# One decoder kernel, one core: the scan's products with B given to GpSimd, and the splitting of the cross weights moved to earlier stages

## The chip, the cores and the metric

The kernel runs as one program on one core of a Trainium2 chip. The metric is the device time of one execution in microseconds, median over runs. The engines are named as the profile names them: PE (TensorE), DVE (VectorE), ACT (ScalarE), POOL (GpSimd), SP (the queue that issues transfers). Each engine works through its own instructions strictly in program order and waits on semaphores where the program says so.

## What is computed

Two pre-norm decoder layers on x of shape (8, 128, 256): causal attention, a long convolution with a gate, a feed-forward block with quantised weights, then a selective scan, a cross attention with fp8-rounded weights, and a mixture of experts. The part around which the change turns is the scan, with 256 channels, 16 states and 1024 positions (8 batches of 128):

```python
dA = jnp.exp(jnp.einsum('bld,dn->bldn', dt, A))
dBx = jnp.einsum('bld,bln,bld->bldn', dt, B, x)
def step(h, inp):
    dA_t, dBx_t, C_t = inp
    h = dA_t * h + dBx_t
    y_t = jnp.einsum('bdn,bn->bd', h, C_t)
    return (h, y_t)
```

The other part is a preparation of weights for the cross attention: each weight matrix is scaled by a factor that comes from its sum of squares, and written as the sum of two 16-bit halves (high and low).

## The kernel before

Stages follow one another: attention, convolution, feed-forward (`ffn`), scan, cross attention, experts. Channels are laid on 128 partitions in two chunks (c = 0, 1).

**Scan.** The loop has 32 steps, i = 2n + c, for 16 states n and 2 channel chunks c; a step works on 128 x 1024 numbers. In one step:

- ACT makes dA(i) = exp(dt * A) (L1024), into one of two buffers, when scan i-2 is over.
- PE spreads row n of B over 128 partitions into PSUM banks 0 and 1 (`spread`, L1050), and the row of C into banks 2 and 3.
- DVE multiplies dtx = dt * x by the B in PSUM to dBx(i) (L975), runs the recurrence `tensor_tensor_scan` (L979) over dA(i) and dBx(i), and multiplies the states by C in PSUM, "read" (L984).
- PE adds read(i) up in PSUM by a product with the identity (`accumulate`, L1058).

PE's own order in the loop is: `accumulate(2n)`, `spread(n+1)` of B, `spread(n+1)` of C, `accumulate(2n+1)`. `accumulate(i)` waits for read(i). Buffers dBx, dA, state and read are double.

**Splitting.** `Projections` (called `w`) holds 26 chunks of 128 x 1024 weights. To split one, ACT scales it (L1241) into one of two scratch tiles and casts the high half (L1243), and POOL subtracts (L1249) to get the low half. ACT may be at most two chunks ahead of POOL. All 26 stand in the scan loop, one behind each of the steps 0 to 25.

**What comes before the splitting.** Within the attention loop over batches b, DVE takes means over heads of eight weight tiles (`mean`, L1196 and L1197), ACT takes sums of squares (`square`, L1182), and POOL subtracts the means (`centre`, L1206), spread over b = 1 to 6 by the table `beside`. The sums are totalled and turned into factors at the start of the scan stage (`total_pool`, `total_vector`, `root`).

**Attention loop.** For batch b, DVE does add(b-1), divide(b,0), shift(b+1,0), divide(b,1), statistics, the means, rotate(b+2), shift(b+1,1). ACT does turned_o(b-1), turned_p(b,0), exponential(b,1), turned_qk(b+1), turned_p(b,1), exponential(b+1,0), the squares, values(b+2). rotate ends with an addition of two SBUF tiles (L277). The convolution starts with a wait on `w.squared`, since the tile XN is scratch for the squares.

**Feed-forward.** 16 half-steps u: ACT does a Silu (L783) and a sum of squares (L789), DVE a product (L722) and, every other u, a rounding (L712, L714), POOL a product with the norm's weight (L865).

## Time and profile before

| | |
|---|---|
| median of 3 runs | 1294.21 us (1289.71 to 1295.01) |
| profiled execution, its own time | 1295.41 us |
| its span, first to last instruction | 1293.6 us |
| scan loop in that span | 354.5 to 507 us |
| attention in that span | 15 to 165 us |
| busy in the span | PE 79%, DVE 70%, ACT 47%, POOL 35% |

A busy share is an average over stages that have different limits; which engine sets the pace has to be read in each stage by itself. The page's chain follows the work that ended last back from the last instruction, at each step to what released it. Rows of a timeline give the start and the duration in us, the engine, the line, the operation, and in brackets how long the engine was idle before and what it waited for.

### The profile page before, as it was taken

Reading aid. Unit: us, or ns where it says so; the run is one execution under the profiler, and the core shown is the slowest. Engines: PE = TensorE matmul, PEld = TensorE weight load, DVE = VectorE, ACT = ScalarE, POOL = GpSimd, SP = SyncE. Lnnn points to the kernel's source line nnn. Section 1 sums busy time; section 2 is a strip of 40 time slices with the busy share of each in tenths; the row PEclk is TensorE's granted clock in tenths of the full one; section 3 lists DMA queues with packets and bytes.
Section 4 is the critical chain, followed back from the end, with each engine's and each line's share of the span. In section 5 each row is a group of like instructions: output and inputs, shape, how many; then the busy total and the mean of one; then the engine's idle time right before and its main releaser. Section 6 shows DMA issues by size and latency. Waiting matters only on the chain.

```text
span 1293.6 us, 15285 instructions
## 1 busy us (share of the span) xinstructions
PE 1026.7 (79%) x5194; PEld 639.5 (49%) x5204; DVE 902.1 (70%) x1501; ACT 607.4 (47%) x1457; POOL 448.1 (35%) x247
## 2 busy tenths in 40 slices
PE   5998876365556766477878899899887799999998
PEld 3777732124122222245556566666655465555555
DVE  4567689887699998887887877676888444333222
ACT  2444461065566651365566667777566223111111
POOL 0012244050076640256666645445554422000000
PEclk9879789777778787699999999999998899999999
DMA  9500000401000000000000062000003000000000
GB/s 339 220 1 1 1 0 0 133 15 26 0 1 1 0 0 1 1 1 1 1 1 2 1 159 66 2 1 2 1 1 115 1 1 1 1 17 1 1 1 17
DMA packets 23773, 36.56 MB, mean 28 GB/s; under 512 B 3584, under 2 KB 19904, under 8 KB 22592
## 3 DMA queue, kind: packets, MB, share of 16 engines
q1 hardware_dynamic: 23696, 35.58, 8.4%
q8 instruction: 42, 0.69, 0.2%
q14 instruction: 35, 0.29, 0.1%
HBM read 34.53 MB, written 1.05 MB: 28 GB/s over the span
## 4 chain that ended last, share of the span: by engine, by line
PE 37%; DVE 22%; ACT 10%; issue 8%; POOL 1%; DVEq 0%; ACTq 0%; POOLq 0%
PE ps L2150 12%; PE ps L2174 8%; DVE arena L979 6%; PE ps L1725 3%; DVE arena L975 3%; PE ps L1709 3%; ACT arena L1024 3%; PE ps L1699 2%; PE ps L1692 2%; ACT arena L2004 2%; DVE arena L1831 2%; PE ps L1738 2%; DVE arena L1825 2%; PE ps L2162 1%; PE ps L1717 1%
## 5 line engine op out<-in xcount | busy, mean ns | idle before, releaser
L2198 DVE TENSOR_TENSOR arena<-arena,ps 128x512 f32<-128x512 f32 (+1 forms) x56 | 38.5, 687 | 151.3 <-ACT arena L2238 151.3
L2238 ACT ACTIVATE arena<-ps,arena 128x512 f32<-128x512 f32 (+1 forms) x56 | 38.4, 687 | 167.5 <-PE ps L2150 167.5
L1058 PE MATMUL ps<-arena,ident 128*128 128x512 f32 x128 | 83.9, 791 | 37.6 <-DVE arena L984 37.6
L1995 ACT ACTIVATE arena<-ps,arena 128x512 f32<-128x512 f32 x96 | 68.1, 775 | 88.3 <-PE ps L1699 88.0
L2174 PE MATMUL ps<-wide,arena 128*128 128x256 f32 (+1 forms) x448 | 106.2, 380 | 0.0
L2066 POOL TENSOR_TENSOR arena<-arena 128x1024 f32<-128x1024 bf16 x32 | 67.9, 2122 | 107.8 <-DVE arena L1638 107.8
L2077 POOL TENSOR_TENSOR arena<-arena 128x12 f32<-128x12 f32 x32 | 73.1, 2283 | 91.9 <-DVE arena L1836 91.7
L2004 ACT ACTIVATE arena<-ps,arena 128x128 f32<-128x128 f32 x256 | 91.1, 383 | 22.8 <-DVE arena L1816 22.8
L2150 PE MATMUL ps<-XT,wide 128*128 128x512 f16 (+1 forms) x384 | 93.3, 380 | 0.6 <-DVE X L1866 0.6
L2174 PEld LDWEIGHTS ps<-wide,arena 128*128 128x128 f32 (+1 forms) x448 | 84.9, 190 | 17.7 <-issue 1.6
L1717 PE MATMUL ps<-ident,arena 128*128 128x128 f32 x256 | 44.0, 297 | 56.1 <-DVE arena L1825 55.7
L1816 DVE TENSOR_REDUCE arena<-ps 128x4 f32<-128x512 f32 x64 | 43.9, 691 | 52.0 <-PE ps L1709 52.0
L1692 PE MATMUL ps<-wide,arena 128*128 128x512 f16 x256 | 65.8, 393 | 17.2 <-POOL arena L2062 10.4
L1841 DVE TENSOR_TENSOR arena<-ps,arena 128x512 f32<-128x512 f32 x96 | 60.3, 683 | 27.5 <-POOL arena L2077 27.5
L979 DVE TENSOR_TENSOR_SCAN arena<-arena 128x1024 f32<-128x1024 f32 x32 | 74.8, 2338 | 1.1
L1738 PE MATMUL ps<-side,arena 128*128 128x256 f16 x512 | 70.2, 284 | 5.8 <-POOL arena L2071 5.8
L1709 PEld LDWEIGHTS ps<-arena 128*128 128x128 f32 x512 | 67.2, 192 | 10.2 <-ACT arena L1995 1.2
L1825 DVE TENSOR_TENSOR arena<-arena 128x512 f32<-128x512 f32 x64 | 68.6, 1072 | 2.2
L2071 POOL TENSOR_TENSOR arena<-arena 128x1024 bf16<-128x1024 f32 x32 | 69.2, 2161 | 2.5
L1709 PE MATMUL ps<-arena 128*128 128x128 f32 x512 | 67.4, 275 | 0.6 <-ACT arena L1995 0.6
L1058 PEld LDWEIGHTS ps<-arena,ident 128*128 128x128 f32 x128 | 28.4, 234 | 79.9 <-DVE arena L984 55.4
L1717 PEld LDWEIGHTS ps<-ident,arena 128*128 128x128 f32 x256 | 28.5, 147 | 79.6 <-DVE arena L1825 79.5
(319 smaller groups left out, 2439.2 us busy)
## 6 DMA issues: line engine op xcount, KB each, us to landing
side<-in_wproj SPq DMA_DIRECT2D x1, 4096.0 KB, 14.2
wide<-in_w_down SPq DMA_DIRECT2D x1, 3584.0 KB, 12.7
wide<-in_w_gate SPq DMA_DIRECT2D x2, 1728.0 KB, 12.1
side<-in_w_up SPq DMA_DIRECT2D x3, 1024.0 KB, 9.3
arena<-in_taps SPq DMA_DIRECT2D x1, 2048.0 KB, 15.7
wide<-in_wq SPq DMA_DIRECT2D x1, 2048.0 KB, 10.6
wide<-in_wqx SPq DMA_DIRECT2D x1, 2048.0 KB, 16.0
wide<-in_w_kv_x SPq DMA_DIRECT2D x1, 2048.0 KB, 24.0
```

Of the source, the lines that this page charges most:

```text
L979: dve.tensor_tensor_scan(state[i % 2], dA[i % 2], dBx[i % 2], 0.0, ALU.mult, ALU.add).then_inc(state_ready, 1)
L1058: last = pe.matmul(ps[:, 4 + 2 * c + j, :], k.ident[:, :], read[i % 2][:, 512 * j:512 * j + 512], start=(n == 0), stop=(n == NST - 1), ski ...
L1692: last = pe.matmul(ps[:, bank, :], x[:, c * S:(c + 1) * S], rhs, start=(i == 0), stop=(i == len(steps) - 1))
L1709: last = pe.matmul(ps[:, 4 + t, i * P:(i + 1) * P], tt[:, MAXB + h, :], tt[:, h // 2, :], start=(i == 0), stop=True, skip_group_check=True)
L1717: last = pe.transpose(ps[:, 4 + t, i * P:(i + 1) * P], p[t][:, i, :], k.ident[:, :])
L1738: last = pe.matmul(ps[:, 7, 0:D], cq[g % 2][:, i, :], w.parts(k.side, ((2 * path + half) * QH + i) * D)[part][:, 0:D], start=(half == 0 an ...
L1825: dve.tensor_tensor(p[t], p[t], rden[:, t, :].unsqueeze(2).broadcast_to([P, MAXB, S]), ALU.mult).then_inc(pn_ready, 1)
L2004: last = act.activation(p[t][:, i, :], ps[:, 4 + t, i * P:(i + 1) * P], ACT.Exp, bias=mx[:, t, i:i + 1], accum_out=den[:, t, i:i + 1])
L2071: pool.tensor_tensor(flat(cq[g % 2]), flat(cs), flat(cm), ALU.subtract).then_inc(cq_ready, 1)
L2077: pool.tensor_tensor(rs, var, minus_half, ALU.pow).then_inc(rs_ready, 1)
L2150: last = pe.matmul(ps[0:m, 2 * up + n % 2, :], y[:, c, :], x[:, c, :], start=(t == 0), stop=(t == len(steps) - 1))
L2174: last = pe.matmul(ps[:, 6 + b // 2, b % 2 * D:(b % 2 + 1) * D], hid[n % 2][0:m, b * S:(b + 1) * S], down[0:m, j, :], start=(j == 0 and b ...
```

## The change

**Scan.** ACT copies the spread B of state n from PSUM to SBUF (`take_b`), into the tiles that held the rows of B and C. POOL makes dBx from that copy for 28 of the 32 steps; for steps 3, 11, 19 and 27 (`MINE`) DVE still makes it from PSUM. On ACT `take_b(n+1)` stands behind the exponential of step 2n and ahead of that of step 2n+1. PE's order is as before; `spread` of B for n+1 now waits for `take_b(n)`. The waits on POOL's product i are: the copy of B for n, and the end of scan i-2.

**Splitting.** Of the 26 chunks 12 are split in the attention loop (three each at b = 4, 5, 6, 7), 6 in the feed-forward block (u = 5, 7, 9, 11, 13, 15) and 8 in the scan (steps 4, 7, 10, ..., 25). So that the factors are there in time, the means and squares are moved to b = 1 to 3 (the squares of the last four tiles to b = 5 and 6), and totals, roots and ranges are done in three parts. POOL's queue in attention becomes: total, root (a power on POOL in place of ACT's square root), the eight `centre`, the twelve subtractions. `ranges` stands on DVE behind rotate(5). The convolution now waits for the twelfth split.

```diff
@@ -218,7 +218,12 @@
     w = k.proj
-    beside = {1: [0], 2: [1], 3: [2], 4: [3], 5: [4, 5], 6: [6, 7]}
+    beside = {1: [0, 1], 2: [2, 3, 4], 3: [5, 6, 7]}
+    squares = {1: [0, 1, 2], 2: [3, 4, 5, 6, 7], 5: [8, 9], 6: [10, 11]}
+    splits = {4: [0, 1, 2], 5: [3, 4, 5], 6: [6, 7, 8], 7: [9, 10, 11]}
+    halves = [junk_half for junk_half in (k.XN[:, 0:B // 2, :], k.XN[:, B // 2:, :])]
+    unsplit = [t.rearrange("p b d -> p (b d)") for t in halves]
+    late = k.arena[:, 15360:17408]
@@ -316,8 +321,12 @@
                 w.mean(dve, link, i)
+            if b == 3:
+                w.total_vector(dve, link, 0)
...
                 rotate(b + 2)
+            if b == 3:
+                w.ranges(dve, link, 0)
@@ -371,10 +380,12 @@
                 exponential(b + 1, 0)
-            for i in beside.get(b, ()):
-                w.square(act, i, junk)
+            for i in squares.get(b, ()):
+                w.square(act, i, junk if i < 8 else late)
...
                 values(b + 2)
+            for i in splits.get(b, ()):
+                w.split_scalar(act, i, unsplit[i % 2])
@@ -475,8 +486,13 @@
     def gpsimd(pool, link):
+        link(pool.memset(w.minus_half[:, :], -0.5))
+        w.total_pool(pool, 0)
+        w.root(pool, 0)
...
             w.centre(pool, i)
+        for i in range(w.EARLY):
+            w.split_pool(pool, i, unsplit[i % 2])
@@ -550,9 +566,12 @@
     def gpsimd(pool, link):
+        w.total_pool(pool, 1)
...
         for h in range(NHC):
+            if h == 1:
+                w.root(pool, 1)
@@ -561,8 +580,9 @@
         dve.memset(ones, 1.0).then_inc(ones_ready, 1)
-        dve.wait_ge(w.squared, 8)
+        dve.wait_ge(w.split, w.EARLY)
         k.norm_vector(dve, link, 2, early=B - 1)
+        w.total_vector(dve, link, 1)
@@ -596,6 +616,7 @@
                 dve.reciprocal(w_inv[:, :], k.wmean[:, :]).then_inc(inv_ready, 1)
+                w.ranges(dve, link, 1)
@@ -616,9 +637,6 @@
             act.activation(raw[n], raw[n], ACT.Copy, bias=-ROUND).then_inc(rounded, 1)
-        for i in range(8, 12):
-            w.square(act, i, junk)
@@ -797,6 +818,9 @@
                 square(u - 1)
+            if u in split_at:
+                i = w.EARLY + split_at.index(u)
+                w.split_scalar(act, i, unsplit[i % 2])
@@ -863,6 +887,9 @@
             pool.tensor_tensor(h[u // 2][:, half], raw[u % 3], lnw[:, half], ALU.mult).then_inc(h_ready, 1)
+            if u in split_at:
+                i = w.EARLY + split_at.index(u)
+                w.split_pool(pool, i, unsplit[i % 2])
@@ -891,6 +918,7 @@
...
+    split_at = range(4, 28, 3)
@@ -934,8 +971,9 @@
         k.norm_vector(dve, link, 4)
-        w.total_vector(dve, link)
-        dve.wait_ge(decay_exp, 1)
+        w.total_vector(dve, link, 2)
+        w.ranges(dve, link, 2)
@@ -953,27 +991,30 @@
...
             dve.wait_ge(dt_ready, c + 1)
-            link(dve.tensor_tensor(dtx[:, c, :], dt[:, c, :], k.XT[:, c, :], ALU.mult))
+            dve.tensor_tensor(dtx[:, c, :], dt[:, c, :], k.XT[:, c, :], ALU.mult).then_inc(dtx_ready, 1)
...
         for i, (n, c) in enumerate(STEPS):
-            dve.wait_ge(b_psum, n + 1)
-            wait(dve, state_ready, i - 1)
-            dve.tensor_tensor(dBx[i % 2], dtx[:, c, :], banks(0), ALU.mult).then_inc(dBx_ready, 1)
-            dve.wait_ge(dBx_ready, i + 1)
+            if i in MINE:
+                dve.wait_ge(b_psum, n + 1)
+                wait(dve, state_ready, i - 1)
+                dve.tensor_tensor(dBx[i % 2], dtx[:, c, :], banks(0), ALU.mult).then_inc(mine_ready, 1)
+                dve.wait_ge(mine_ready, MINE.index(i) + 1)
+            else:
+                dve.wait_ge(dBx_ready, theirs(i))
@@ -999,10 +1040,10 @@
         k.norm_scalar(act, 4)
-        w.root(act)
+        act.wait_ge(w.split, w.MIDDLE)
...
-        act.activation(decay, decay, ACT.Exp).then_inc(decay_exp, 1)
@@ -1016,6 +1057,13 @@
             act.activation(tmp[c], tmp[c], ACT.Ln, bias=1.0).then_inc(dt_log, 1)
+        def take_b(n):
+            act.wait_ge(b_psum, n + 1)
...
+            wait(act, dBx_ready, theirs(KC * (n - 1) - 1))
+            act.copy(spread_b[n % 2], banks(0)).then_inc(b_taken, 1)
...
+        take_b(0)
@@ -1024,8 +1072,11 @@
                            scale=decay[:, c, n:n + 1]).then_inc(dA_ready, 1)
-            if i < len(w.chunks):
-                w.split_scalar(act, i, unsplit[i % 2])
+            if c == 0 and n + 1 < NST:
+                take_b(n + 1)
+            if i in split_at:
+                j = w.MIDDLE + split_at.index(i)
+                w.split_scalar(act, j, unsplit[j % 2])
@@ -1037,15 +1088,19 @@
...
             last.then_inc(dt_psum, 1)
-        def spread(n, rows, bank, done, free):
-
-            wait(pe, free, KC * n)
+        def spread(n, rows, bank, done):
...
+            if bank:
+                wait(pe, read_ready, KC * n)
+            else:
+                wait(pe, b_taken, n)
+                wait(pe, mine_ready, sum(i < KC * n for i in MINE))
@@ -1059,18 +1114,18 @@
...
             if n + 1 < NST:
-                spread(n + 1, b_parts, 0, b_psum, dBx_ready)
-                spread(n + 1, c_parts, 2, c_psum, read_ready)
+                spread(n + 1, b_parts, 0, b_psum)
+                spread(n + 1, c_parts, 2, c_psum)
@@ -1081,9 +1136,17 @@
     def gpsimd(pool, link):
-        w.total_pool(pool)
-        for i in range(len(w.chunks)):
-            w.split_pool(pool, i, unsplit[i % 2])
+        w.total_pool(pool, 2)
+        w.root(pool, 2)
+        for i, (n, c) in enumerate(STEPS):
+            if i not in MINE:
+                pool.wait_ge(dtx_ready, min(i, 1) + 1)
+                pool.wait_ge(b_taken, n + 1)
+                wait(pool, state_ready, i - 1)
+                pool.tensor_tensor(dBx[i % 2], dtx[:, c, :], spread_b[n % 2], ALU.mult).then_inc(dBx_ready, 1)
+            if i in split_at:
+                j = w.MIDDLE + split_at.index(i)
+                w.split_pool(pool, j, unsplit[j % 2])
@@ -1099,6 +1162,7 @@
     RANGE = 60000.0
+    EARLY, MIDDLE = 12, 18
@@ -1206,36 +1269,54 @@
-    def total_pool(self, pool):
-        pool.wait_ge(self.squared, 16)
-        pool.partition_all_reduce(self.norm2_all[:, :], self.norm2[:, :], P,
+    PARTS = ((0, 8, 0, 4), (8, 12, 4, 6), (12, 16, 6, 7))
...
+    def total_pool(self, pool, part):
+        lo, hi, _, _ = self.PARTS[part]
+        pool.wait_ge(self.squared, hi)
+        pool.partition_all_reduce(self.norm2_all[:, lo:hi], self.norm2[:, lo:hi], P,
...
-    def total_vector(self, dve, link):
-        dve.wait_ge(self.summed, 1)
-        n2 = self.norm2_all[:, 0:12].rearrange("p (m c) -> p m c", c=KC)
-        dve.tensor_tensor(self.total[:, 0:6], n2[:, :, 0], n2[:, :, 1], ALU.add)
-        link(dve.tensor_reduce(self.total[:, 6:7], self.norm2_all[:, 12:16], AX.X, ALU.add))
-        link(dve.tensor_tensor(self.total[:, 0:4], self.total[:, 0:4], self.w_scale[:, :], ALU.mult))
-        link(dve.tensor_tensor(self.total[:, 0:4], self.total[:, 0:4], self.w_scale[:, :], ALU.mult))
-        link(dve.tensor_scalar(self.total[:, :], self.total[:, :], 1e-30, None, ALU.max))
-        dve.sem_inc(self.totalled, 1)
-        dve.wait_ge(self.rooted, 1)
-        link(dve.reciprocal(self.ranged[:, :], self.total[:, :]))
-        link(dve.tensor_scalar(self.ranged[:, :], self.ranged[:, :], self.RANGE, None, ALU.mult))
+    def total_vector(self, dve, link, part):
+        lo, hi, m0, m1 = self.PARTS[part]
+        t = self.total[:, m0:m1]
+        dve.wait_ge(self.summed, 2 * part + 1)
+        link(dve.tensor_reduce(t, self.norm2_all[:, lo:hi].rearrange("p (m c) -> p m c", m=m1 - m0), AX.X, ALU.add))
+        if part == 0:
+            link(dve.tensor_tensor(t, t, self.w_scale[:, :], ALU.mult))
+            link(dve.tensor_tensor(t, t, self.w_scale[:, :], ALU.mult))
+        dve.tensor_scalar(t, t, 1e-30, None, ALU.max).then_inc(self.totalled, 1)
...
+    def root(self, pool, part):
+        _, _, m0, m1 = self.PARTS[part]
+        pool.wait_ge(self.totalled, 2 * part + 1)
+        pool.tensor_tensor(self.ranged[:, m0:m1], self.total[:, m0:m1], self.minus_half[:, 0:m1 - m0],
+                           ALU.pow).then_inc(self.summed, 1)
...
+    def ranges(self, dve, link, part):
+        _, _, m0, m1 = self.PARTS[part]
+        dve.wait_ge(self.summed, 2 * part + 2)
+        if part:
+            dve.tensor_scalar(self.ranged[:, m0:m1], self.ranged[:, m0:m1], self.RANGE, None,
+                              ALU.mult).then_inc(self.totalled, 1)
+            return
+        link(dve.tensor_scalar(self.ranged[:, m0:m1], self.ranged[:, m0:m1], self.RANGE, None, ALU.mult))
         for c in range(KC):
-            link(dve.tensor_tensor(self.factor[:, c, :], self.in_scale[:, c, :], self.w_scale[:, :], ALU.mult))
-            link(dve.tensor_tensor(self.factor[:, c, :], self.factor[:, c, :], self.ranged[:, 0:4], ALU.mult))
-        dve.sem_inc(self.factors_ready, 1)
-
-    def root(self, act):
-        act.wait_ge(self.totalled, 1)
-        act.activation(self.total[:, :], self.total[:, :], ACT.Sqrt).then_inc(self.rooted, 1)
+            last = dve.tensor_tensor(self.factor[:, c, :], self.in_scale[:, c, :], self.w_scale[:, :], ALU.mult)
+        link(last)
+        for c in range(KC):
+            last = dve.tensor_tensor(self.factor[:, c, :], self.factor[:, c, :], self.ranged[:, 0:4], ALU.mult)
+        last.then_inc(self.totalled, 1)
...
         if i == 0:
-            act.wait_ge(self.factors_ready, 1)
+            act.wait_ge(self.totalled, 2)
+            act.wait_ge(self.centred, 6)
+        if i == self.EARLY:
+            act.wait_ge(self.totalled, 4)
             act.wait_ge(self.centred, 8)
+        if i == self.MIDDLE:
+            act.wait_ge(self.totalled, 6)
...
         act.mul(tmp, tensor[:, at:at + self.SPLIT], scale).then_inc(self.scaled, 1)
```

## Rows read from the trace of the kernel before

**Rows 1.** Page, the chain that ended last, by line, whole span.

```profile
PE ps L2150 12%; PE ps L2174 8%; DVE arena L979 6%; PE ps L1725 3%; DVE arena L975 3%; PE ps L1709 3%; ACT arena L1024 3%; PE ps L1699 2%; PE ps L1692 2%; ACT arena L2004 2%; DVE arena L1831 2%; PE ps L1738 2%; DVE arena L1825 2%; PE ps L2162 1%; PE ps L1717 1%
```

**Rows 2.** Windows by stage: the scan loop; columns are named in its head.

```profile
core 0: us, PE busy (x) PEld busy (x) DVE busy (x) ACT busy (x) POOL busy (x), PEclk, DMA share, GB/s
...
354.50:507.00 152.50, 97.84 (x185) 33.24 (x185) 150.28 (x98) 89.41 (x83) 83.67 (x26) 0.79 0.00 0
```

**Rows 3.** Timeline of one step of the scan loop, all engines, 416 to 420 us.

```profile
414.77 3.26 POOL L1249 TENSOR_TENSOR wide<-XN,wide 128x1024 f16<-128x1024 f32 x1 [1.44 <-ACT wide L1243]
416.14 1.14 ACT L1024 ACTIVATE arena<-arena 128x1016 f32<-128x1016 f32 x1 [1.45 <-DVE arena L979]
416.14 1.22 DVE L984 TENSOR_TENSOR arena<-arena,ps 128x1024 f32<-128x1024 f32 x1
417.19 1.13 ACT L1241 ACTIVATE arena<-wide,ranged 128x1024 f32<-128x1024 f32 x1
417.27 1.21 DVE L975 TENSOR_TENSOR arena<-arena,ps 128x1024 f32<-128x1024 f32 x1
...
417.41 2.41 PE L1058 MATMUL ps<-arena,ident 128*128 128x512 f32 x4 [2.38 <-DVE arena L984]
...
418.35 1.04 ACT L1243 CAST wide<-arena 128x1024 f16<-128x1024 f32 x1
418.52 2.29 DVE L979 TENSOR_TENSOR_SCAN arena<-arena 128x1024 f32<-128x1024 f32 x1
```

**Rows 4.** Timeline, first step of the scan loop, POOL and DVE.

```profile
355.31 2.13 POOL L1249 TENSOR_TENSOR wide<-arena,wide 128x1024 f16<-128x1024 f32 x1 [45.34 <-ACT wide L1243]
355.80 3.77 DVE L979 TENSOR_TENSOR_SCAN arena<-arena 128x1024 f32<-128x1024 f32 x1
```

**Rows 5.** Groups of instructions by line: PE's accumulate and spread.

```profile
L1058 PE MATMUL ps<-arena,ident 128*128 128x512 f32 x128 | 83.9, 791 | 37.6 <-DVE arena L984 37.6
...
L1050 PE MATMUL ps<-arena 80*128 80x512 bf16 x64 | 24.1, 464 | 27.8 <-DVE arena L984 20.2 <-ACT arena L1018 7.6
```

**Rows 6.** Timeline of PE in the scan loop: the slowest and the quickest accumulate and spread.

```profile
360.88 3.63 PE L1058 MATMUL ps<-arena,ident 128*128 128x512 f32 x4 [9.50 <-DVE arena L984]
...
403.28 0.61 PE L1050 MATMUL ps<-arena 80*128 80x512 bf16 x2 [0.72 <-DVE arena L984]
403.72 1.88 PE L1058 MATMUL ps<-arena,ident 128*128 128x512 f32 x4
...
411.00 1.06 PE L1050 MATMUL ps<-arena 80*128 80x512 bf16 x2
```

**Rows 7.** Timeline of POOL's centring in attention, products of 2048 and of 1024 (two).

```profile
61.83 3.60 POOL L1206 TENSOR_TENSOR wide<-wide,head_mean 128x2048 f32<-128x2048 f32 x1 [61.39 <-DVE head_mean L1197]
...
131.14 3.90 POOL L1206 TENSOR_TENSOR wide<-wide,head_mean 128x1024 f32<-128x1024 f32 x2 [13.09 <-DVE head_mean L1197]
```

**Rows 8.** Timeline of DVE in attention: rotate's last line, and means.

```profile
48.64 0.69 DVE L277 TENSOR_TENSOR arena<-arena 128x512 f32<-128x512 f32 x1
...
59.28 2.25 DVE L1196 TENSOR_REDUCE head_mean<-wide 128x16 f32<-128x2048 f32 x1
...
63.04 2.95 DVE L277 TENSOR_TENSOR arena<-arena 128x512 f32<-128x512 f32 x1
```

**Rows 9.** Timeline of ACT in attention: square, copy from PSUM, next exponential.

```profile
111.99 1.99 ACT L1182 ACTIVATE XN<-wide,in_scale 128x2048 f32<-128x2048 f32 x1
...
115.83 1.01 ACT L352 COPY arena<-ps 128x1024 f32<-128x1024 f32 x1 [0.50 <-PE ps L424]
121.02 1.06 ACT L347 ACTIVATE arena<-arena 128x1024 f32<-128x1024 f32 x1 [4.18 <-DVE arena L286]
```

**Rows 10.** Groups by line in the feed-forward block: ACT, and POOL's product.

```profile
L783 ACT ACTIVATE arena<-ps,arena 128x512 f32<-128x512 f32 x15 | 10.2, 681 | 0.9 <-PE ps L829 0.9
L789 ACT ACTIVATE arena<-arena 128x512 bf16<-128x512 f32 x16 | 10.1, 629 | 0.4 <-DVE arena L722 0.3
...
L865 POOL TENSOR_TENSOR arena<-arena 128x512 f32<-128x512 f32 x15 | 19.2, 1280 | 43.2 <-DMA arena<-in_ln_ffn 31.9 <-DVE arena L722 11.3
```

More of the change, by code:

```diff
@@ L672, in ffn @@
     gate, up, down = k.ternary
+    w = k.proj
+    unsplit = [k.XT[:, c, :] for c in range(KC)]
+    split_at = (5, 7, 9, 11, 13, 15)
     lnw_loaded = k.sem("ff_lnw_loaded")
@@ L916, in scan @@
     dBx_ready = k.sem("sc_dBx_ready")
+    mine_ready = k.sem("sc_mine_ready")
+    dtx_ready = k.sem("sc_dtx_ready")
+    b_taken = k.sem("sc_b_taken")
     state_ready = k.sem("sc_state_ready")
@@ L921, in scan, with theirs @@
     STEPS = [(n, c) for n in range(NST) for c in range(KC)]
+    MINE = (3, 11, 19, 27)
+    spread_b = [b_rows, c_rows]
+    def theirs(i):
+        return sum(j not in MINE for j in range(i + 1))
     def banks(i):
@@ L954, in cut @@
             dve.sem_inc(parts_ready, 1)
-        cut(b_rows, b_parts, 2)
+        cut(b_rows, b_parts, 3)
         for c in range(KC):
@@ L1001, in scalar @@
         k.norm_scalar(act, 4)
-        w.root(act)
+        act.wait_ge(w.split, w.MIDDLE)
         k.turn_scalar(act, 2)
         act.wait_ge(w_loaded, 96)
-        act.activation(decay, decay, ACT.Exp).then_inc(decay_exp, 1)
+        act.activation(decay, decay, ACT.Exp).then_inc(low_ready, 1)
         act.wait_ge(low_psum, 1)
@@ L1060, in accumulate @@
             last.then_inc(summed, 1)
-        pe.wait_ge(low_ready, 3)
+        pe.wait_ge(low_ready, 4)
         pe.wait_ge(parts_ready, 1)
-        spread(0, b_parts, 0, b_psum, dBx_ready)
+        spread(0, b_parts, 0, b_psum)
         pe.wait_ge(parts_ready, 2)
@@ L1067, in tensor @@
         pe.wait_ge(dt_relu, 2)
-        spread(0, c_parts, 2, c_psum, read_ready)
+        spread(0, c_parts, 2, c_psum)
         for n in range(NST):
```

10 lines of the change are left out of this document (5 added, 5 removed).

## The prediction, written before the changed kernel was run

> **What bounds the kernel now.** I read the page first, then the windows by stage, then the timeline of the two places that the change touches. In the chain [rows 1] the reader sees that the scan is one of several stages that count: its recurrence (L979) is the largest DVE line, and the product that the change takes from DVE (L975) has 3% of the span. The scan loop by itself [rows 2] has DVE busy for 150.28 of 152.50 us: DVE sets its pace. One step [rows 3] takes 4.71 us: 2.29 us of scan, 1.22 of read and 1.21 of product, with nothing between. ACT and POOL are behind that: the ACT row waited 1.45 us for the scan's end, and the exponential (1.14), the scaling (1.13) and the cast (1.04) are done 0.9 us after the next scan starts.
>
> Two more things in these rows decide the case. First, a POOL operation and a scan don't run beside each other. The first split [rows 4] ran alone from 355.31 to 357.44, and the scan that came at 355.80 took 3.77 us in place of 2.29, until 2.13 us after that split's end. The other way round [rows 3], the POOL row that came at 414.77, within a scan that ended at about 416.1 (the read starts there), ended at 418.03, 1.9 us after the scan, so it took 3.26 us. The read and the product, with one input in PSUM, ran at 1.22 and 1.21 us beside it. Today each split just fits into the 2.42 us of those two. Second, ACT works in order, so what stands ahead of an exponential delays it.
>
> **The scan loop after, step by step.** Taking L975 from 28 steps would by itself give 28 x 1.21 = 34 us. But `take_b(n+1)` stands on ACT ahead of the exponential of step 2n+1. It waits for `spread(n+1)` of B, which stands on PE behind `accumulate(2n)`, and that waits for read(2n). Before, the same spread was needed only one product later, after scan 2n+1, so the way over PE was hidden. Now scan 2n+1 can't start before this has run, one after the other, counted from the end of scan 2n:
>
> - read(2n) 1.22 us [rows 3];
> - accumulate(2n): 83.9 us over 32 accumulates is 2.62; between 1.88 and 3.63 [rows 5, 6];
> - spread: 24.1 us over 32 pairs is 0.75; between 0.61 and 1.06 [rows 5, 6];
> - the copy of 128x1024 from PSUM, 1.01 [rows 9];
> - then two things at once: the exponential, 1.14, and POOL's product 2n+2, which has waited for this copy only (scan 2n is over). The trace has no product of two 1024-wide f32 tiles on POOL; the nearest are the centring's, 3.90 for two of 1024, so 1.95 each [rows 7], and the lone split, 2.13 [rows 4]. I take 2.0. It gets to SBUF ahead of the scan, so the scan waits for the 2.0;
> - hand-overs between engines: 0.05 from read to PE, 0.03 to 0.08 for the others, as between neighbouring rows of [rows 3]; five, 0.3.
>
> That is 7.9 us. Then scan 2n+1, 2.29; at its end POOL starts product 2n+3 (2.1 with its hand-over), which outlasts read(2n+1), so scan 2n+2 starts 2.1 after; and that scan, 2.29. An ordinary pair takes 14.6 us where it took 9.42: 5.2 more, 15 times (the last state copies no B), **+77**. The four steps of `MINE` have no POOL product, and the four products behind the even splits come late; there scan 2n starts 0.85 earlier: 8 x 0.85, **-7**. DVE's own product in `MINE` lies in the stall and costs nothing; if the stall went, it would cost 1.21.
>
> The eight splits. At steps 4, 10, 16 and 22 ACT's scaling and cast (2.1) stand between `take_b` and the exponential of the odd step, and on POOL the subtraction (2.0) stands ahead of product 2n+1 (2.0), for which the scan waits: 4 x 6.2, **+25**. At steps 7, 13, 19 and 25 scan 2n+1 goes first; then POOL does subtraction, product 2n+2 and product 2n+3 before scan 2n+2 gets its turn: about 3.0 each, **+12**. Scan loop: 77 - 7 + 25 + 12 = **+107**. With the quick accumulate and spread it is 15 x 0.9 less (+94), with the slow ones 15 x 1.3 more (+127); a product of 2.13 adds 5. The granted clock was 0.79 in this loop [rows 2], so both levels occur; with longer gaps on PE the slow end is as likely as the quick one, and I keep the mean.
>
> **Attention.** Means and squares are the same instructions as before, earlier. At b = 1 to 3 DVE has 2.4 (two means in place of one, 2.25 and a small operation each [rows 8]), 3.7 and 1.6 us more (a mean of a tile half as wide counted as half); at b = 4 to 6 it has as much less. While POOL waits for the totals, rotate's L277 isn't held up by a `centre`: today that makes 2.95 of 0.69 [rows 8], about 2 us a batch, so 5.7 less in b = 1 to 3. New at b = 3: five small totals (0.9), and `ranges`, three linked groups of small operations with two SBUF inputs or in tensor_scalar form. POOL has then begun eight `centre` in a row, four of them 3.60 [rows 7]; each group waits for one, as L277 does: 3 x 3.6 = 10.8, bounded below by 3.6 if the groups slip through together. The power of `root` is hidden behind rotate(5); uncovered it would cost what a POOL instruction takes here, some 2. Behind POOL's wait for the sums stand all its `centre` and subtractions; the first to wait for those is ACT's first split at b = 4, and since `ranges` holds DVE while POOL centres, that wait is paid already. Together b = 1 to 3: 7.7 - 5.7 + 0.9 + 10.8, **+14**.
>
> The splits put 3 x 2.15 = 6.5 us on ACT in each of b = 4 to 7, between exponential(b+1,0) and turned_o(b), and b = 5 and 6 get two squares of 2.1 to 2.2 [rows 9] as well. What ACT has free there is its wait of 4.18 us before exponential(b+1,1) and the old square's 2.2, together 6.4 [rows 9]; of these 2.4 go with the mean and 2.3 with the held-up L277, so 1.7 stay. At b = 4, 6.5 against 1.7 makes 4.8 and DVE gives back 4.7: 0. At b = 5, 10.8 against 1.7 is 9.1, less 3.3 given back: 6. At b = 6 there is no rotate to hide behind: 8. The late turned_p(b,0) also puts its mix on PE ahead of the next turn: 1.9 in three batches, 6. At b = 7 the splits delay turned_o(7), and the convolution waits for the last subtraction: 3. I take **+35** (14 + 23, rounded down), between +15 (ranges slips through, PE's part hidden) and +42.
>
> **Feed-forward.** A batch of two half-steps keeps ACT for 2 x (0.68 + 0.63 + 0.19) and a copy, 3.4 us, and POOL for 2 x 1.28 [rows 10], in a period of 4.1 (POOL's 19.2 busy and 11.3 of waiting for DVE's L722 over 15 half-steps are 2.03 each). A split adds 2.15 on ACT and 2.0 on POOL: 5.5 and 4.6, so ACT sets the pace, 1.4 more in five batches; the sixth split, at u = 15, stands ahead of the last square and costs its 2.15 and part of its subtraction: **+10**, between 4 and 14. Totals in the convolution and before the scan loop are a handful of operations of 0.2 us while PE works: 0; if uncovered, 1 each. No transfer is moved, and SP's queue stays as it is.
>
> **The sum.** 107 + 35 + 10 = 152. The profiled execution took 1295.4, so 1447; it lies 1.2 over the median of the runs, so **1446 us**. A measurement of this kernel can tell about 0.5%, 6.5 us.
>
> **Rivals.**
>
> 1. *The port alone* (7%). If the copy of B came in time after all, the scans and POOL's operations would still have to take turns: 28 x 4.4, 4 x 4.71 and 8 x 2.0 are 158 against 151, +7, and with attention and feed-forward 1346. Against it speaks the order on ACT and PE, which leaves the copy no way to come earlier. The Trainium skill, page "SBUF — State Buffer", section "Who interferes with whom", has the rule: a DVE instruction with two SBUF inputs and a GpSimd instruction that reads SBUF exclude each other, and whoever comes second waits for the whole of the other. By that rule the trace agrees: 3.77 in place of 2.29. It speaks against this change by itself: what leaves DVE comes back as waiting.
> 2. *DVE's pace* (4%, the other side). If POOL's products ran beside the scans, as L984 and L975 run beside L1249, and `take_b` ended inside the 1.45 us that ACT waits today (3.57 where no split stands), a step would be 3.55 and the loop 33 us shorter: 1261 with the earlier stages covered, 1294 with 33 us of them. From a copy that ends over 1.45 us after scan 2n, it is lost.
> 3. *The splits find cover* (15%). Attention and feed-forward cost nothing, as ACT is busy 47% overall; only the scan grows: 1401. For it speaks the means' neutral sum; against it ACT's 1.7 us of room.
> 4. *PE at its slow level throughout* (16%). Longer gaps, accumulates of 3.63: +127, attention +42: 1473.
>
> My forecast has 58%, with a range of its own from 1420 to 1465. The range to hold the time 8 times in 10 reaches over rivals 3 and 4: 1390 to 1480. Rival 2 gives faster 2% and same 2%; everything else is slower, 96%.
>
> **What would show it.** Right: in the scan loop ACT's copy waits for PE in each pair; the gap between read(2n) and scan 2n+1 is some 5 to 7 us; DVE's busy time there falls to about 118 us while the loop grows to about 260; some L979 rows show 4.3 and more, since they wait within the instruction; in attention some small operations of `ranges` last over 3 us, and ACT's splits stand in a row of 6.5 us in b = 4 to 7. Wrong: a pair under 10 us; copies of B that end before read(2n) does; a loop that shrinks. What would make the number wrong with the mechanism right: a POOL product much under 2.0 us, a PE clock at one end, or another order in which POOL and DVE get their turns.

## The result, and the profile after

The changed kernel takes **1469.5 us** (median of 4 runs, 1464.8 to 1472.7) against 1293.5 us for the kernel before in the runs beside it: 1.136 times as long, 95% interval 1.132 to 1.140. The forecast was 1446 us, 1390 to 1480, slower with 96%: the sign and that range held, the sum was 23 us short, and the time lies just above the narrower range of 1420 to 1465 that the forecast gave its own account. Line numbers from here on are those of the changed kernel, and in rows of a run those of that run, which differ by a few lines; the changed kernel's scan is L1020, its read L1025, GpSimd's product L1146, ACT's copy of the row L1064.

The chain that ended last, by line: GpSimd's product has come in and the scan has lost share [rows 1].

```profile
PE ps L2231 10%; PE ps L2255 7%; DVE arena L1020 3%; PE ps L1806 3%; POOL arena L1146 3%; PE ps L1790 2%; PE ps L442 2%; PE ps L1773 2%; DVE arena L1912 2%; PE ps L1113 2%; PE ps L1780 2%; ACT arena L2085 2%; PE ps L405 2%; PE ps L1819 2%; DVE arena L603 1%
```

Where the time went can be cut out of the two traces at DVE's last rows of each stage (last addition to X in attention, convolution and feed-forward, first scan, last read):

| us | before | after | change | forecast |
|---|---|---|---|---|
| attention (from 15.0) | 150.0 | 200.1 | +50.1 | +35 |
| convolution | 80.1 | 89.0 | +8.9 | 0 |
| feed-forward | 71.0 | 85.7 | +14.7 | +10 |
| preparation of the scan | 39.7 | 37.0 | -2.7 | 0 |
| scan loop | 151.0 | 260.5 | +109.5 | +107 |
| all behind it | 786.8 | 783.6 | -3.2 | 0 |

One trace doesn't fix every stage to the microsecond. Attention is the same code in the changed kernel and in runs 1 to 5 and 7 below, and took 192.0 to 200.1 us in their traces; most of that spread lies ahead of the second addition to X. The convolution, by contrast, took 88.9 or 89.0 us in each of the seven traces that have it as the change made it.

The windows of attention and of the scan loop show the loop longer by over 100 us, with every engine busy for a smaller share of it than in [rows 2], and TensorE's granted clock lower in both: 0.65 in the loop against 0.79, 0.68 in attention against 0.82. The kernel before, attention:

```profile
15.00:165.00 150.00, 133.69 (x840) 104.44 (x848) 92.46 (x134) 61.18 (x74) 22.01 (x8) 0.82 0.24 92
```

The changed kernel, attention and loop:

```profile
core 0: us, PE busy (x) PEld busy (x) DVE busy (x) ACT busy (x) POOL busy (x), PEclk, DMA share, GB/s
15.00:216.00 201.00, 156.81 (x840) 125.56 (x848) 98.62 (x146) 92.92 (x107) 49.71 (x22) 0.68 0.18 69
...
422.50:687.50 265.00, 115.96 (x185) 41.92 (x186) 149.51 (x73) 67.04 (x65) 86.99 (x36) 0.65 0.00 0
```

The first pair of steps, as a timeline (weight loads left out), answers to [rows 3]:

```profile
429.16 1.22 DVE L1025 TENSOR_TENSOR arena<-arena,ps 128x1024 f32<-128x1024 f32 x1
430.43 3.78 PE L1113 MATMUL ps<-arena,ident 128*128 128x512 f32 x4 [8.55 <-DVE arena L1025]
434.01 1.00 PE L1105 MATMUL ps<-arena 80*128 80x512 bf16 x2
435.05 1.01 ACT L1064 COPY arena<-ps 128x1024 f32<-128x1024 f32 x1 [10.93 <-PE ps L1105]
435.95 2.17 ACT L1072 ACTIVATE arena<-arena 128x1016 f32<-128x1016 f32 x2
436.19 2.36 POOL L1146 TENSOR_TENSOR arena<-arena 128x1024 f32<-128x1024 f32 x1 [4.92 <-ACT arena L1064]
437.20 3.49 DVE L1020 TENSOR_TENSOR_SCAN arena<-arena 128x1024 f32<-128x1024 f32 x1 [6.82 <-ACT arena L1072]
```

The reader is to follow one hand-over to the next: the read of the even step ends, PE accumulates (3.78 us), spreads B (1.00), ACT copies the row (1.01), and only then do ACT's exponential and GpSimd's product start. The odd scan, free since 430.4, starts 6.82 us later. It shows 3.49 us, not 2.29, because GpSimd's product runs until 438.55: DVE waits inside the instruction. Over the loop, by line:

```profile
L1020 DVE TENSOR_TENSOR_SCAN arena<-arena 128x1024 f32<-128x1024 f32 x32 | 102.3, 3198 | 114.4 <-ACT arena L1072 47.9 <-POOL arena L1146 46.3 <-issue 20.1
L1146 POOL TENSOR_TENSOR arena<-arena 128x1024 f32<-128x1024 f32 x28 | 70.4, 2524 | 94.0 <-ACT arena L1064 58.7 <-DVE arena L1006 26.0 <-DVE arena L1020 9.3
L1113 PE MATMUL ps<-arena,ident 128*128 128x512 f32 x126 | 97.1, 924 | 28.5 <-DVE arena L1025 28.5
L1064 ACT COPY arena<-ps 128x1024 f32<-128x1024 f32 x15 | 15.2, 1012 | 188.0 <-PE ps L1105 188.0
```

All 15 copies in the loop waited for PE's spread. ACT stood idle for 188.0 us ahead of them in sum, 12.5 each; that is not the loss, since ACT would have been idle for part of it anyway.

### The profile page after: what moved, and what is told of

Same layout as the page of the kernel before. It is cut to its first block, busy times and chain, and to the rows that moved or that the text cites. A ratio compares the mean times of both kernels' runs of the same rounds, so it can differ in the third digit from the quotient of the medians.

```text
span 1470.9 us, 15349 instructions
## 1 busy us (share of the span) xinstructions
PE 1069.2 (73%) x5194; PEld 670.8 (46%) x5204; DVE 905.2 (62%) x1477; ACT 620.1 (42%) x1472; POOL 493.2 (34%) x281
## 4 chain that ended last, share of the span: by engine, by line
PE 44%; DVE 21%; issue 20%; ACT 9%; POOL 5%; DMA 0%; DVEq 0%; ACTq 0%; SPq 0%; POOLq 0%
PE ps L2231 10%; PE ps L2255 7%; DVE arena L1020 3%; PE ps L1806 3%; POOL arena L1146 3%; PE ps L1790 2%; PE ps L442 2%; PE ps L1773 2%; DVE arena L1912 2%; PE ps L1113 2%; PE ps L1780 2%; ACT arena L2085 2%; PE ps L405 2%; PE ps L1819 2%; DVE arena L603 1%
## 5 line engine op out<-in xcount | busy, mean ns | idle before, releaser
L1020 DVE TENSOR_TENSOR_SCAN arena<-arena 128x1024 f32<-128x1024 f32 x32 | 102.3, 3198 | 114.4 <-ACT arena L1072 47.9
L1105 PE MATMUL ps<-arena 80*128 80x512 bf16 x64 | 27.2, 519 | 128.8 <-DVE arena L1025 121.2
L1113 PE MATMUL ps<-arena,ident 128*128 128x512 f32 x128 | 97.9, 919 | 28.5 <-DVE arena L1025 28.5
L1146 POOL TENSOR_TENSOR arena<-arena 128x1024 f32<-128x1024 f32 x28 | 70.4, 2524 | 94.0 <-ACT arena L1064 58.7
L1064 ACT COPY arena<-ps 128x1024 f32<-128x1024 f32 x16 | 16.2, 1011 | 188.0 <-PE ps L1105 188.0
L1113 PEld LDWEIGHTS ps<-arena,ident 128*128 128x128 f32 x128 | 37.0, 298 | 83.6 <-DVE arena L1025 47.2
L1105 PEld LDWEIGHTS ps<-arena 80*128 80x128 bf16 x64 | 5.7, 112 | 150.3 <-DVE arena L1025 129.5
## 6 DMA issues: line engine op xcount, KB each, us to landing
wide<-in_w_down SPq DMA_DIRECT2D x1, 3584.0 KB, 12.7
```

Source lines behind the costliest of these rows:

```text
L1020: dve.tensor_tensor_scan(state[i % 2], dA[i % 2], dBx[i % 2], 0.0, ALU.mult, ALU.add).then_inc(state_ready, 1)
L1113: last = pe.matmul(ps[:, 4 + 2 * c + j, :], k.ident[:, :], read[i % 2][:, 512 * j:512 * j + 512], start=(n == 0), stop=(n == NST - 1), ski ...
L1146: pool.tensor_tensor(dBx[i % 2], dtx[:, c, :], spread_b[n % 2], ALU.mult).then_inc(dBx_ready, 1)
```

## The experiments

Two theories of the loop went in. *Queue*: the copy stands ahead of the odd exponential on ACT and behind the accumulate on PE, as the forecast had it. *Port*: scan and product exclude each other, and that alone is the loss. For the earlier stages the theories stand in the expectations. Each run is compared with the kernel before on the same chip (medians 1293.0 to 1295.1).

**1. PE's order.** The spread of B goes ahead of the accumulate of the even step.

```diff
+            if n + 1 < NST:
+                spread(n + 1, b_parts, 0, b_psum)
             accumulate(2 * n)
             if n + 1 < NST:
-                spread(n + 1, b_parts, 0, b_psum)
                 spread(n + 1, c_parts, 2, c_psum)
```

> One edit to the changed kernel: PE spreads the next state's B ahead of accumulate(2n) in place of behind it. The queue theory (the loop grew because the exponential of the odd step stands on ACT behind a copy that waits for PE's accumulate): the copy no longer waits for read(2n); what is left of the stall is PE's own backlog of the accumulate before, 2 to 3 us a pair, so the loop goes from 260 to 200 to 215 us and the time from 1469 to about 1415 (1405 to 1430). The port theory (the loop grew because scans and GpSimd's products exclude each other): the same operations still take turns, the time stays within 10 us of 1469.

Measured: 1420.1 us, 1.097 (1.094 to 1.101); loop 208.5 us, 52.0 less.

**2. ACT's order.** The copy goes behind the odd exponential.

```diff
-            if c == 0 and n + 1 < NST:
+            if c == 1 and n + 1 < NST:
                 take_b(n + 1)
```

> One edit to the changed kernel: on ACT the copy of the next B stands behind the exponential of the odd step in place of ahead of it; PE's order is as in the changed kernel. The queue theory: scan 2n+1 follows read(2n) at once; the copy, still late, now delays only GpSimd's product 2n+2, so the loop goes from 260 to 195 to 215 us and the time to about 1412 (1400 to 1428). The port theory: no change, within 10 us of 1469.

Measured: 1421.6 us, 1.099 (1.095 to 1.103), 10 us above the value and inside its range; loop 212.4 us, 48.1 less.

**3. Both.**

> Both edits together: B's spread ahead of accumulate(2n), and the copy behind the odd exponential. The queue theory: no scan waits for ACT or PE any more; what is left is the turn-taking of 32 scans of 2.3 us, 28 products of 2.35 and 8 splits of 2.1, some 160 to 175 us with the four steps of DVE, so the loop is still longer than the 151 us of the kernel before, and the time is about 1380 (1370 to 1392). The port theory: within 10 us of 1469. If scans and products could overlap, the loop would fall to about 120 us and the time to 1330.

Measured: 1377.7 us, 1.064 (1.059 to 1.069); loop 168.9 us. The two orders were worth 91.6 of the loop's 109.5 us. What is left lies with GpSimd, as the lines of the loop show: the scans still show 3.20 us, 0.91 more than an undisturbed one, which is 29 us of taking turns over 32 scans; outside themselves they wait only 22.9 us, nearly all of it for a product that GpSimd hasn't finished.

```profile
L1020 DVE TENSOR_TENSOR_SCAN arena<-arena 128x1024 f32<-128x1024 f32 x32 | 102.5, 3204 | 22.9 <-POOL arena L1147 22.7
...
L1147 POOL TENSOR_TENSOR arena<-arena 128x1024 f32<-128x1024 f32 x28 | 78.3, 2809 | 66.8 <-DVE arena L1006 26.3 <-DVE arena L1020 25.5 <-ACT arena L1064 14.9
```

**4. No product on GpSimd.** All 32 on DVE from PSUM, no copy; the splits stay where the change put them. This prices the moves by themselves.

```diff
-    MINE = (3, 11, 19, 27)
+    MINE = tuple(range(32))
...
+        dve.wait_ge(dtx_ready, 2)
         for i, (n, c) in enumerate(STEPS):
...
-        take_b(0)
...
-            if c == 0 and n + 1 < NST:
-                take_b(n + 1)
...
-                wait(pe, b_taken, n)
```

> The changed kernel with all 32 products on DVE from PSUM again, and no copy of B on ACT; the splitting stays moved (12 in attention, 6 in feed-forward, 8 in the scan). This prices the moves alone. By the stages of the two traces (attention 50, convolution 9, feed-forward 15 longer, the rest 6 shorter): the loop is back at 151 us, the time is 1293 + 68, about 1361 (1353 to 1370). If the earlier stages had grown only because of something in the scan, it would come back to 1294.

Measured: 1360.5 us, 1.052 (1.048 to 1.057); loop 149.7 us, every scan 2.29 us. So without any change to the products the kernel is 67.5 us slower; by the stages of the trace 66.8 us of it lie ahead of the scan loop. Having 18 splits fewer in the loop saves it 1.3 us: DVE's pace had hidden them.

**5. Half and half.** Run 3 with the even products on DVE.

```diff
-    MINE = (3, 11, 19, 27)
+    MINE = tuple(range(0, 32, 2))
...
             if i in MINE:
-                dve.wait_ge(b_psum, n + 1)
+                dve.wait_ge(b_taken, n + 1)
```

> Both orders of the run before (spread of B ahead of the accumulate, ACT's copy behind the odd exponential) stay; in addition DVE makes the product of every even step itself from PSUM once ACT has copied the row (16 products on DVE, 16 on GpSimd). Port theory (what is left of the loop after the two orders, 169 us, is scan and GpSimd product taking turns: L1020 still 3.20 us on average against 2.29 alone): 12 turns fewer, loop 143 to 148 us, 1354 us (1348 to 1362). Rival (DVE's own work is what is left): 12 more products of about 1.15 us on DVE, loop about 183 us, 1391 us.

Measured: 1353.1 us, 1.046 (1.041 to 1.051); loop 143.6 us. Twelve more products on DVE made the loop 25.3 us shorter, so DVE's own work was not what remained in run 3. How much of it was the turns and how much the wait for finished products isn't parted by this run, which has fewer of both. The loop is also 6.1 us below run 4's, which has as many splits in it, and 7.4 below that of the kernel before: with the orders put right, the loop gains when GpSimd takes half the products. In the scan's line the waiting is down to a mean of 0.38 us (2.666 less 2.29):

```profile
L1020 DVE TENSOR_TENSOR_SCAN arena<-arena 128x1024 f32<-128x1024 f32 x32 | 85.3, 2666 | 2.4 <-POOL arena L1147 1.9
```

**6 to 8. The earlier stages, each on run 4.** Run 6: `ranges` ahead of the rotation at b = 3, GpSimd's centring behind it.

```diff
             if b == 3:
                 w.total_vector(dve, link, 0)
+            if b == 3:
+                w.ranges(dve, link, 0)
             if b + 2 < B:
                 rotate(b + 2)
-            if b == 3:
-                w.ranges(dve, link, 0)
...
+        pool.wait_ge(w.totalled, 2)
         for i in range(len(w.centring)):
             w.centre(pool, i)
```

> On the kernel with all products on DVE (1360.5): in attention DVE's five small operations that make the splits' factors stand ahead of the rotation of batch 5, and GpSimd's centring starts behind them. Port theory (three of the five took 3.5 to 3.6 us each because each one waited for a whole centring operation): 10.8 us less, about 2.5 us more for waiting on GpSimd's power, 1352 us (1349 to 1356). Rival (attention after is set by PE at its lower clock or by ACT's splits): 1360 us (1357 to 1364).

Measured: 1347.8 us, 1.041 (1.037 to 1.046): 12.7 less than run 4 and 1.2 below the range that was expected. Of attention's 12.2 us less, 10.8 are in the batch with `ranges` (from one addition to X to the next, 32.3 us in run 4, 21.5 here); the new wait, put at 2.5, was shorter. The timeline at b = 3, first in the changed kernel, then in run 6:

```profile
107.03 22.16 POOL L1269 TENSOR_TENSOR wide<-wide,head_mean 128x2048 f32<-128x2048 f32 x8
107.19 3.99 DVE L282 TENSOR_TENSOR arena<-arena 128x512 f32<-128x512 f32 x1
111.11 3.57 DVE L1303 TENSOR_SCALAR ranged<-ranged 128x4 f32<-128x4 f32 x1
114.71 3.60 DVE L1305 TENSOR_TENSOR factor<-in_scale,w_scale 128x4 f32<-128x4 f32 x2
118.34 3.53 DVE L1308 TENSOR_TENSOR factor<-factor,ranged 128x4 f32<-128x4 f32 x2
```

```profile
103.02 0.17 DVE L1301 TENSOR_SCALAR ranged<-ranged 128x4 f32<-128x4 f32 x1 [1.19 <-POOL ranged L1291]
103.22 0.24 DVE L1303 TENSOR_TENSOR factor<-in_scale,w_scale 128x4 f32<-128x4 f32 x2
103.49 0.24 DVE L1306 TENSOR_TENSOR factor<-factor,ranged 128x4 f32<-128x4 f32 x2
```

Three rows of one or two operations on four columns took 3.5 to 3.6 us each beside the centring, and 0.17 to 0.24 ahead of it, for 1.19 us of waiting for GpSimd's power.

Run 7: the second all-reduce and its power go from the head of the convolution to its end, DVE's part into the feed-forward stage.

```diff
     def gpsimd(pool, link):
-        w.total_pool(pool, 1)
         pool.wait_ge(k.ctx_loaded, 48)
...
+        w.total_pool(pool, 1)
+        w.root(pool, 1)
```

> On the kernel with all products on DVE (1360.5): GpSimd's second all-reduce and its power are moved from the head of the convolution to behind its last product, DVE's part of them to the feed-forward stage. Theory (the all-reduce keeps GpSimd from the first products for about 6 us ahead of it and 7 us behind it, so that PE's first matmul comes late): convolution 7 to 8 us shorter, 1353 us (1350 to 1356). Rival (the convolution is longer because PE enters it at its lower clock): 1360 us (1357 to 1364).

Measured: 1352.7 us, 1.045 (1.040 to 1.050): 7.8 less, the convolution back at its 80.1 us. GpSimd at the head of the convolution in the kernel before, where X was done at 165.0, then GpSimd and PE in the changed kernel, where it was done at 215.1 (timelines):

```profile
165.22 4.12 POOL L559 TENSOR_TENSOR arena<-side 128x512 f32<-128x512 f32 x4 [14.69 <-DVEq L325]
...
220.71 0.44 POOL L1277 PARTITION_ALL_REDUCE norm_all<-norm  x1 [6.23 <-issue]
228.16 2.03 POOL L578 TENSOR_TENSOR arena<-side 128x512 f32<-128x512 f32 x2 [7.00 <-issue]
229.33 2.04 PE L648 MATMUL ps<-arena 128*128 128x512 f32 x2 [8.57 <-POOL arena L578]
```

The all-reduce shows 0.44 us of work, but 6.23 us ahead of it and 7.00 us behind it in which GpSimd waited for nothing that the profile shows; the products that PE needs stood behind both.

Run 8: the twelve splits of attention go into the convolution (four on ACT behind each rounding of a weight, one on GpSimd behind the products of each of twelve heads).

```diff
-            for i in splits.get(b, ()):
-                w.split_scalar(act, i, unsplit[i % 2])
...
-        for i in range(w.EARLY):
-            w.split_pool(pool, i, unsplit[i % 2])
...
             act.activation(raw[n], raw[n], ACT.Copy, bias=-ROUND).then_inc(rounded, 1)
+            for i in range(4 * n, 4 * n + 4):
+                w.split_scalar(act, i, unsplit[i % 2])
...
+            if 3 <= h < 3 + w.EARLY:
+                w.split_pool(pool, h - 3, unsplit[h % 2 ^ 1])
```

> On the kernel with all products on DVE (1360.5): the twelve splits of the attention stage are made in the convolution, where ACT was busy 20 of 88 us; squares, centring and factors stay in attention. Theory (ACT's splits stand in attention between the copies and exponentials that PE waits for): attention 20 to 28 us shorter, the convolution 2 to 12 us longer through GpSimd's halves of the splits, 1341 us (1332 to 1350). Rival (attention is longer because of centring and PE's lower clock, the splits are hidden there): attention as it is, 1365 us (1360 to 1373).

Measured: 1330.6 us, 1.027 (1.021 to 1.033): 29.9 less than run 4 and 1.4 below the range that was expected. Attention is 28.4 us shorter, just over the 28 that were named, and the convolution 2.6 shorter, which was not expected. The latter isn't a free place for splits: without them GpSimd gets to the all-reduce at 165.8, inside attention, so the 8.9 us of run 7 are saved too, and against that convolution of 80.1 us the twelve splits cost 6.3. How they had stood in the way shows in the timelines of ACT and PE of the changed kernel, around batch 5:

```profile
138.84 1.15 ACT L1322 ACTIVATE XN<-wide,factor 128x1024 f32<-128x1024 f32 x1
...
139.99 0.44 PE L453 MATMUL ps<-ident,arena 128*128 128x128 f32 x2
...
142.15 1.04 ACT L1324 CAST wide<-XN 128x1024 f16<-128x1024 f32 x1
143.31 1.15 ACT L1322 ACTIVATE XN<-wide,factor 128x1024 f32<-128x1024 f32 x1
144.49 1.04 ACT L1324 CAST wide<-XN 128x1024 f16<-128x1024 f32 x1
145.44 0.37 ACT L367 COPY arena<-ps 128x256 f32<-128x256 f32 x1
145.86 2.08 PE L460 MATMUL ps<-arena 128*128 128x256 f32 x4 [4.56 <-ACT arena L367]
```

ACT's small copy (L367) takes its input from PE's L453, which was done at 140.43. It stands on ACT behind three splits, 6.6 us in a row from 138.84, so it comes at 145.44, and PE's output product (L460), which needs it, leaves PE idle for 4.56 us. The third split shares its scratch tile with the first, which GpSimd reads until 143.29; ACT paused only 0.12 us for it, so the two scratch tiles are not what cost the time.

**9 to 11. The findings together.** Run 9 has the scan of run 5; means spread as in the kernel before and the squares nearly so, the first all-reduce behind the fourth centring; the twelve splits and the four squares of the other inputs in the convolution, the second all-reduce behind its products; no split in the feed-forward stage, five of its six in the preparation of the scan and one in the loop. Its edits, beside those of runs 3, 5, 7 and 8, in short:

```diff
-    beside = {1: [0, 1], 2: [2, 3, 4], 3: [5, 6, 7]}
-    squares = {1: [0, 1, 2], 2: [3, 4, 5, 6, 7], 5: [8, 9], 6: [10, 11]}
+    beside = {1: [0], 2: [1], 3: [2], 4: [3], 5: [4, 5], 6: [6, 7]}
+    squares = {1: [0], 2: [1, 2], 3: [3, 4], 4: [5, 6], 5: [7]}
...
+        for i in range(8, 12):
+            w.square(act, i, junk)
         act.wait_ge(inv_ready, 1)
...
         act.activation(decay, decay, ACT.Exp).then_inc(low_ready, 1)
+        for j in (12, 13):
+            w.split_scalar(act, j, unsplit[j % 2])
```

> The findings put together: scan loop with both orders changed and even products on DVE, odd ones on GpSimd (143.6 us measured with 8 splits; here 9); the twelve first splits in the convolution; five of the six splits of the feed-forward stage moved to the preparation of the scan, where ACT and GpSimd wait for PE about 12 us, the sixth to the loop; squares and means spread over the attention's batches as in the kernel before, the first all-reduce late in attention, the second behind the convolution's last product. If each cost is the one that the single runs showed, and the new places hide what they take: 15 + attention 151 + convolution 81 + feed-forward 72 + preparation 39 + loop 146 + rest 785 = 1289 us (1281 to 1300), 0 to 1% below the kernel before. Rival (splits cost about 2 us each wherever they stand, on GpSimd's shared port): 14 splits of the moved ones add 20 us and more, 1310 us or above.

Measured: 1296.4 us, 1.001 (1.000 to 1.003), inside the range and 7 above the value. The convolution took 88.5 us where 81 was expected. GpSimd stood behind its fourth pair of products, waiting for ACT's first split, and PE waited for products (timeline row, and PE's line in the convolution):

```profile
183.55 2.12 POOL L1337 TENSOR_TENSOR wide<-XN,wide 128x1024 f16<-128x1024 f32 x1 [8.16 <-ACT wide L1331]
```

```profile
L649 PE MATMUL ps<-arena 128*128 128x512 f32 x32 | 19.4, 691 | 21.3 <-POOL arena L572 19.9 <-ACT XT L169 0.7 <-DVE arena L602 0.6
```

Run 10 is run 9 with all products on DVE, as in run 4.

> As the combined run, but all 32 products on DVE, no copy of the row and PE's order as in the kernel before. If sharing the products is what shortens the loop: loop 150 us, 4 to 6 us more than the combined run. Rival (the loop gains nothing from sharing once few splits are left in it): the same time within 2 us.

Measured: 1297.4 us, 1.003 (1.001 to 1.004). The loop took 149.7 us against 143.9, and the profiled spans differ by 4.7; but the medians differ by only 1.0 us, inside the 2 us of the rival, and the two intervals overlap. So the loop is shorter by sharing; that the whole is, these runs don't settle.

Run 11 is run 9 with the four squares behind the splits and GpSimd's first split one head later; DVE's totals of those squares also move one batch forward in the feed-forward stage.

```diff
-        for i in range(8, 12):
-            w.square(act, i, junk)
         act.wait_ge(inv_ready, 1)
...
+        for i in range(8, 12):
+            w.square(act, i, junk)
...
-            if 3 <= h < 3 + w.EARLY:
-                w.split_pool(pool, h - 3, unsplit[h % 2 ^ 1])
+            if 4 <= h < 4 + w.EARLY:
+                w.split_pool(pool, h - 4, unsplit[h % 2])
```

> As the combined run, but in the convolution ACT's four squares stand behind its splits, and GpSimd takes the first split behind its fifth pair of products, not its fourth. In the combined run GpSimd stood 8.2 us at the fourth pair, waiting for ACT's first split, and PE stood 19.9 us for products. If that wait is the convolution's 8 us: convolution 81 us against 88.5, 1289 us (1285 to 1293), a ratio of 0.996 to the kernel before. Rival (twelve splits cost the convolution 8 us through the shared port anyway): the time of the combined run, 1296 us within 2.

Measured: **1289.4 us** (1287.5 to 1292.3), ratio **0.996** (0.995 to 0.998) to the kernel before: the change's two ideas, put where their waits are covered and with half the products, make the kernel 0.4% (5 us) faster in place of 13.6% slower. The sum came as expected by luck, since its parts did not: the wait at the first split fell to 5.61 us and the convolution to 84.6, not 81. Over the kernel before it has -5.8 in the loop, +3.0 in the preparation with its five splits, -0.4 in feed-forward; attention and convolution together have 229.7 us against 230.1.

## Why the forecast was right, and where it was short

**Scan loop, +107 against +109.5: the mechanism was right, and shown.** The copy waited for PE in every pair (15 of 15); undoing either half of the order took 48 to 52 us off the loop and both 91.6, and with both undone what GpSimd costs was left (19.2 over run 4). The sizes were near. Accumulate was taken at 2.62 us and was 3.08 by the same count (97.1 us for 126 matmuls, four to an accumulate), within its bounds, at a lower granted clock; the product was taken at 2.0 and was 2.36 undisturbed. Counted as the forecast counts, from the end of one even scan to the end of the next, the seven pairs without a split took 14.6 us in the mean where the forecast makes it 14.0 (14.6, less 0.85 in five of them), the four with a split at the even step 20.6 against 20.6, and the four with one at the odd step 17.1 against 17.4. One slip in the sum is small: step 11 is in both lists behind "8 x 0.85", so that there are seven such steps and not eight.

**Attention, +35 against +50.1: each place right, one step wrong.** Of the 50.1, 2.5 us lie ahead of the first addition to X; in six runs with the same code that addition came 2.9 us earlier to 0.1 later than in the kernel before, so they are no cost of the change. From there to b = 3 it cost 17.1 against +14; `ranges` was taken at 3 x 3.6 and held DVE for 3.57, 3.60 and 3.53, and run 6 got 10.8 us of that batch back. The four batches from b = 4 were put at +23 and cost 30.6 (7.5, 10.3, 11.3 and 1.5 by the rows of the additions to X). Run 8 parts these. The splits themselves cost 27.3 (5.1, 11.4, 9.3 and 1.4, run 4 less run 8), where the forecast has 30.9 (4.8, 9.1, 8 and 3, and 6 for PE's mix, with the squares of b = 5 and 6, which run 8 keeps). The step that failed is the cover: DVE, with its means gone, was to give back 4.7 at b = 4 and 3.3 at b = 5. Without the splits (run 8) the four batches were not 8.0 us shorter than in the kernel before but 3.3 longer. What makes up those 3.3, no run parts; PE's granted clock, 0.75 in run 8's attention against 0.82 before, may be some of it.

**Convolution, 0 against +8.9: a step that was missing.** "A handful of operations of 0.2 us while PE works", 1 each if uncovered, counted DVE's part. GpSimd's all-reduce stands ahead of the products on its queue, and its gaps of 6.23 and 7.00 us were on the path; run 7 shows that they were all of it. The kernel before had the same operation behind feed-forward's products, 45.34 us ahead of GpSimd's next row [rows 4], so that row itself could show no gap.

**Feed-forward, +10 against +14.7: the engine that sets the pace was wrong.** The forecast had a batch with a split last 5.5 us because ACT is busy that long. Three batches in a row lasted 7.2, against about 4.4 without a split, and ACT was busy for only 4.83 of that. One such batch, by engine (columns as in the windows above), and ACT's wait in it:

```profile
340.70:347.90 7.20, 3.57 (x10) 1.25 (x10) 4.70 (x5) 4.83 (x10) 4.65 (x4) 0.50 0.00 0
```

```profile
344.60 0.37 ACT L795 COPY arena<-ps 128x256 bf16<-128x256 bf16 x1 [2.33 <-PE ps L843]
```

ACT waits 2.33 us for PE, which waits for DVE's rounding (L735), which stands behind a DVE operation that needs ACT: no engine is full, and the round trip over three of them sets the pace. A part of it that the forecast left out is the port once more: the quantising of DVE (L733) took 0.35 us in five batches and 1.01 in the three where it came beside a subtraction of GpSimd, so 596 ns in the mean against 346 before, 2.0 us in all.

```profile
L733 DVE TENSOR_SCALAR arena<-XN,arena 128x256 f32<-128x256 f32 x8 | 4.8, 596 | 0.1
```

In run 11, without splits, the stage took 70.6 us, so the splits are all of the 14.7; how the other 2.7 of the miss are made up wasn't followed further.

**The rivals.** The port alone (1346 us) had the copy in time, which is run 3; its price of +7 for the turns was too low, since run 3's loop is 17.9 us over that of the kernel before. DVE's pace fell as stated: the copy never started less than 3.7 us after the end of scan 2n. That the splits find cover fell with run 4: they and what belongs to them cost 67.5. PE at its slow level throughout (1473 us) is nearest to the time measured, but by luck: the accumulate was 3.08 us and not its 3.63, and the loop didn't grow by its 127. The 23 us that the forecast lacked came from attention, the convolution and feed-forward.

**What would show it.** The gap between read and odd scan was 6.82 us in the pair shown and 4.65 to 6.87 in the eleven pairs without a split at the even step (5 to 7 named), scans of 4.4 us occurred, the loop was 260. DVE's busy time was not 118 but 149.5: the page counts DVE's waiting inside a scan as busy, 32 x (3.198 - 2.29) = 29 us; without it 120 are left.

## What to carry to other kernels

Before a product is given to another engine, write down for each queue what the new hand-over stands behind: here two orders, each a line or two of code, were worth 92 of 110 us. Work that hides for next to nothing beside an engine that is always busy (18 splits, 1.3 us in run 4) costs about its full time on ACT (12 times 2.2 us) where a round trip over several engines sets the pace (12 splits, 27.3 us in attention). And GpSimd's all-reduce is priced with the gaps on either side of it, not by its own row.

## What was not expected of the hardware

Around GpSimd's all-reduce at the convolution the engine stands still with nothing in the profile to wait for. Ahead of it were 6.23 us in the changed kernel, 6.13 in run 4 and 5.83 in run 7; behind it, ahead of the next elementwise product, 7.00 in the changed kernel and 7.21 in run 4. Within the gap behind it the only transfer of the whole core was one packet of 0.01 MB on the instruction queue. The Trainium skill, page "GPSIMD Engine Reference", section "Instruction dispatch", says that the first call of a freshly loaded kernel on this engine pays about 6 us for loading code, with no visible instruction; the gaps ahead agree with that in size. That code is loaded in them is not shown: this is the kernel's second all-reduce, and no row names a load.

The exclusion between scan and GpSimd's operations (2.29 against 3.49 and 4.4 us), by which the forecast stood, also caught DVE operations on four columns, 0.17 us alone and 3.57 beside a centring. Sharing can still gain: with 16 of 32 products on GpSimd the loop was shorter than with none, 143.6 against 149.7 us.
